# Attention's output stores and new-V loads issued by GpSimd, with reordered loads and a changed treatment of the last sequences

## What was changed

SyncE no longer stores attention's outputs and loads new V in its loop over the sequences: GpSimd does it, after the product for every second group (`new_columns`), from sequence 0 to 29. SyncE's loop now waits for one k_lo more, and issues the q load between the page numbers' register loads and the page loads. The first two new V and the last stores have semaphores of their own. The sums are inverted on VectorE for each sequence (`inverse_q`), and the transposes turn the inverses. For the last two sequences the new columns are scaled in the product that copies them, and GpSimd's product covers 512 columns in place of 544. Of the divisions only that of head 0 is left among the late sequences. The 32 small-weight loads follow the loop over `load_pair`. The diff, without the declarations of semaphores and of `inverse_q`:

```diff
@@ -209,6 +209,7 @@
         mask = sb("mask", [P, 2, KEYS])
         low = sb("low", [P, 4])
         total = sb("total", [P, HK * NB])
+        inverse_q = sb("inverse_q", [P, HK * NB])
         kt23 = sb("kt23", [P, 2, SLOTS, HK * PSIZE])
         kt = [kt01[:, 0], kt01[:, 1], kt23[:, 0], kt23[:, 1]]
         probs = sb("probs", [P, 2 * PER, KEYS])
@@ -384,11 +388,13 @@
                 sp.dma_start(w_raw[:, c:c + 1], wqkv[bass.ds(block_of(j), 1)].rearrange("o p n -> p o n"))\
                   .then_inc(s_wraw[c], 16)
 
-            def load_pages(b, c, first=0, few=NPP):
+            def load_pages(b, c, first=0, few=NPP, with_q=False):
 
                 _, page = nc.values_load_multi_w_load_instructions(
                     pages_all[0:1, bass.ds(b * NPP + first, few)], engines=[SP_ENGINE], min_val=0,
                     max_val=PAGES - 1)
+                if with_q:
+                    load_q(b - 1, (c + 1) % 2)
                 for j in range(few):
                     sp.dma_start(kt[c][:, first + j], kcache[bass.ds(page[j], 1)].rearrange("o d n -> (o d) n"))\
                       .then_inc(s_k[c], 16)
@@ -469,9 +475,9 @@
                 units(i)
             units(ITERS - 1)
 
-            def load_new_v(b, c):
-                sp.dma_start(vn[:, c], v_dram[bass.ds(b, 1)].rearrange("o f h s d -> (o h s) f d"))\
-                  .then_inc(s_vnew[c], 16)
+            def load_first_v(b):
+                sp.dma_start(vn[:, b], v_dram[bass.ds(b, 1)].rearrange("o f h s d -> (o h s) f d"))\
+                  .then_inc(s_vfirst[b], 16)
 
             for u in range(QK_UNITS, UNITS):
                 t, h, c = u % NT, u // NT - QK_BLOCKS, (u - QK_UNITS) % V_RING
@@ -490,17 +496,15 @@
             for c in range(V_RING):
                 sp.wait_ge(s_vstored[c], 16 * TB * (UNITS - QK_UNITS) // V_RING)
             for b in range(2):
-                load_new_v(b, b)
+                load_first_v(b)
             sp.wait_ge(s_qlo, 2)
             load_q(2, 0)
             for b in range(2, K_KEPT):
                 load_new_k(b, b)
                 load_pages(b, b)
-
-            def store_o(b, c):
-                sp.wait_ge(s_o, HALVES * (b + 1))
-                sp.dma_start(o_dram[bass.ds(b, 1)].rearrange("o d n -> (o d) n"),
-                             o_sb[:, c].rearrange("d k n -> d (k n)")).then_inc(s_ostored[c], 16)
+                if b == 2:
+                    sp.wait_ge(s_qlo, 4)
+                    load_q(3, 1)
 
             def load_wo(k, c):
                 sp.dma_start(wo_raw[c][:, :, :], wo[:, bass.ds(k * G, G), :]).then_inc(s_oin[c], 16)
@@ -519,16 +523,11 @@
                     b, c = TB * t + m, m % 2
                     if isinstance(t, int) and b < 2:
                         continue
-                    sp.wait_ge(s_klo, HK * (b - 1))
+                    sp.wait_ge(s_klo, HK * (b - 1) + 1)
                     if not isinstance(t, int) or b + 2 < NB:
-                        load_pages(b + 2, (m + 2) % K_KEPT)
+                        load_pages(b + 2, (m + 2) % K_KEPT, with_q=not isinstance(t, int) or b > 2)
                         load_new_k(b + 2, (m + 2) % K_KEPT)
-                    store_o(b - 2, c)
-                    if not isinstance(t, int) or b + 1 < NB:
-                        sp.wait_ge(s_qlo, 2 * b)
-                    sp.wait_ge(s_pvn, HALVES * (b - 1))
-                    load_new_v(b, c)
-                    if not isinstance(t, int) or b + 1 < NB:
+                    elif b + 1 < NB:
                         load_q(b + 1, 1 - c)
                     if isinstance(t, int) and b == NORMED:
                         for x in range(2):
@@ -552,24 +551,24 @@
             load_inverse(0, 0)
             sp.wait_ge(s_pv, PER * (GROUPS - UNITS_KEPT + 1))
             load_wo(0, 0)
-            store_o(NB - 2, 0)
+            sp.wait_ge(s_o, HALVES * (NB - 1))
+            sp.dma_start(o_dram[NB - 2], o_sb[:, 0].rearrange("d k n -> d (k n)")).then_inc(s_olast, 16)
             for f in range(HALVES):
                 sp.wait_ge(s_o, HALVES * (NB - 1) + f + 1)
                 heads = slice(f * PER, (f + 1) * PER)
                 sp.dma_start(o_dram[NB - 1, :, heads.start * P:heads.stop * P],
-                             o_sb[:, 1, heads].rearrange("d k n -> d (k n)")).then_inc(s_ostored[1], 16)
+                             o_sb[:, 1, heads].rearrange("d k n -> d (k n)")).then_inc(s_olast, 16)
                 if f == 0:
                     sp.wait_ge(s_klo, PAIRS)
                     load_wo(1, 1)
-                    for c in range(2):
-                        sp.wait_ge(s_ostored[c], 16 * NB // 2)
+                    sp.wait_ge(s_olast, 16 * 2)
                     load_heads(1, 1)
                     load_inverse(1, 1)
-            sp.wait_ge(s_ostored[1], 16 * (NB // 2 + 1))
+            sp.wait_ge(s_olast, 16 * 3)
 
             def load_pair(i):
                 for c in range(2):
-                    sp.wait_ge(s_onorm, HEADS * (i - 1) + G * (c + 1))
+                    sp.wait_ge(s_onorm, HEADS * (i - 1) + G * (c + 1) + 1)
                     load_inverse(2 * i + c, c)
                     sp.wait_ge(s_olo, HEADS * (i - 1) + G * (c + 1))
                     load_wo(2 * i + c, c)
@@ -582,6 +581,8 @@
             for c in range(2):
                 sp.wait_ge(s_x1out[c], 16 * NT // 2)
             sp.dma_start(res1[:, :, :], x1_dram.rearrange("(t p) n -> p t n", p=P)).then_inc(s_late, 16)
+            with sp.Fori(2, HK // 2) as i:
+                load_pair(i)
             sp.wait_ge(s_subject, 16)
             sp.wait_ge(s_w2blank, 1)
             for t in range(NT):
@@ -592,8 +593,6 @@
                     q = slice(SEQ * b, SEQ * b + SEQ)
                     sp.dma_start(w2_sb[q, t, q], w2[bass.ds(subj[b], 1)].rearrange("o c d -> (o c) d"))\
                       .then_inc(s_late2, 16)
-            with sp.Fori(2, HK // 2) as i:
-                load_pair(i)
             for t in range(NT):
                 sp.wait_ge(s_final, t + 1)
                 sp.dma_start(out[t * P:(t + 1) * P, :], res1[:, t]).then_inc(s_out, 16)
@@ -658,14 +657,28 @@
                 if fetch:
                     pool.wait_ge(s_rows, TB * t + y // HALVES + 1)
                     pool.wait_ge(s_pv, PER * (mine - UNITS_KEPT + 1))
+                through = x % HALVES == 0 and (isinstance(t, int) is False or HALVES <= k < HALVES * (NB - 1))
+                if through:
+                    pool.wait_ge(s_o, k)
+                    pool.wait_ge(s_pvn, k)
                 if after_start(k - 1):
                     pool.wait_ge(s_nt, k - 1)
-                if isinstance(t, int) and x * PER >= FIRST_LATE and t == NT - 1:
-                    pool.wait_ge(s_norm, PER * (x + 1) - FIRST_LATE)
-                pool.wait_ge(s_exp, PER * (k + 1))
+                late = x * PER - FIRST_LATE
+                if isinstance(t, int) and late >= 0 and t == NT - 1:
+                    pool.wait_ge(s_inv_late, late + PER)
+                    scale = inverse_late[:, late:late + PER].unsqueeze(2)
+                else:
+                    pool.wait_ge(s_exp, PER * (k + 1))
+                    scale = one[:, 0:1].unsqueeze(1)
                 columns = probs[:, x % 2 * PER:x % 2 * PER + PER, L:KEYS]
-                pool.tensor_tensor(new_p[:, x % 2], columns, one[:, 0:1].unsqueeze(1).to_broadcast([P, PER, PSIZE]),
-                                   ALU.mult).then_inc(s_newp, 1)
+                pool.tensor_tensor(new_p[:, x % 2], columns, scale.to_broadcast([P, PER, PSIZE]), ALU.mult)\
+                    .then_inc(s_newp, 1)
+                if through:
+                    b, c = TB * t + x // HALVES - 1, (x // HALVES - 1) % 2
+                    pool.dma_start(o_dram[bass.ds(b, 1)].rearrange("o d n -> (o d) n"),
+                                   o_sb[:, c].rearrange("d k n -> d (k n)")).then_inc(s_ostored[c], 16)
+                    pool.dma_start(vn[:, c], v_dram[bass.ds(b + 2, 1)].rearrange("o f h s d -> (o h s) f d"))\
+                        .then_inc(s_vnew[c], 16)
                 if rows:
                     rows_of(TB * t + z // HALVES, z // HALVES % 2)
                 if fetch:
@@ -685,8 +698,8 @@
 
                 x = n - FIRST_LATE
                 pool.wait_ge(s_inv_late, x + 1)
-                pool.tensor_tensor(probs[:, n % (2 * PER)], probs[:, n % (2 * PER)],
-                                   inverse_late[:, x:x + 1].to_broadcast([P, KEYS]), ALU.mult)\
+                main = probs[:, n % (2 * PER), 0:L]
+                pool.tensor_tensor(main, main, inverse_late[:, x:x + 1].to_broadcast([P, L]), ALU.mult)\
                     .then_inc(s_norm, 1)
 
             def late_group(x):
@@ -700,13 +713,10 @@
                             pool.wait_ge(s_pv, PER * (GROUPS - UNITS_KEPT))
                         if early % 2 == 1:
                             gather(1, 1, early // 2)
-                    else:
-                        if early == HK:
```

(45 more changed lines are left out.)

## What the kernel has to compute

```python
x = x + _L0_cond_ref(x, adapter ids, weight)          # a 512x512 weight per sequence
# layer 1: 32 query heads, 8 key heads, D = 128
q, k, v = projections of x; q, k = rope(rmsnorm(q)), rope(rmsnorm(k))
k_all = concatenate([k_cache[block_table], k]); v_all = concatenate([v_cache[block_table], v])
scores = where(valid, einsum('bqhd,bkhd->bhqk', q, k_all) * SCALE, -1e30)
o = einsum('bhqk,bkhd->bqhd', softmax(scores), v_all)
x = x + einsum('bse,de->bsd', o, Wo)
x = x + einsum('bct,bcd->bdt', x, weights[subjects])  # layer 2: a 32x32 weight per sequence
x = x + base(x) + lora(x)                             # layer 3: top 2 of 8 experts
```

## The kernel as it stood

| what | before |
|---|---|
| time, median of 3 runs | 1288.64 us |
| the profiled execution: its time, its span | 1282.67 us, 1280.8 us |
| busy: TensorE, VectorE, ScalarE, GpSimd | 1171.8, 834.3, 813.4, 665.8 us |
| GpSimd's gathers of V (L615) | 256, 286.3 us busy, 1118 ns each |
| GpSimd's divisions (L681) | 36, 85.0 us busy, 2386 ns each |
| load of q, issue to landing (median) | 7.4 us |
| TensorE busy in 520 to 620, and in 720 to 820 us | 96.52 and 99.95 us |
| small-weight loads in the chain of waits (L588, L593) | 1072.81 to 1101.95 us |
| the load of heads after them in the chain | 1103.31 us, 15.80 us long |

### Profiler output for the unedited kernel

The page is one execution under the profiler, slowest core; times in us unless marked ns, Lnnn a source line. Parts: engine busy times, 40 slices in busy tenths (PEclk is TensorE's granted clock), DMA queues, the critical chain, the costliest instruction groups (busy, mean ns, idle before and its releaser), DMA issues. The chain is left out here.

```text
span 1280.8 us, 27534 instructions
## 1 busy us (share of the span) xinstructions
PE 1171.8 (91%) x7914; PEld 1006.3 (79%) x7914; DVE 834.3 (65%) x1831; ACT 813.4 (64%) x1823; POOL 665.8 (52%) x650
## 2 busy tenths in 40 slices
PE   2799997799999699989999999999997799879998
PEld 1467676688878699989999899989997677667773
DVE  6567886688716577767777777767776546254552
ACT  2267686688837588878888888878885522122210
POOL 0366689988701355645556455555566755053300
PEclk9899999999999899999999999999998999989999
DMA  9999667555566799899898989889996476676001
GB/s 348 412 403 360 234 188 223 186 180 178 161 176 168 241 297 302 277 311 289 278 314 266 306 294 310 289 290 311 314 290 229 146 277 216 198 248 196 1 1 66
DMA packets 223008, 312.93 MB, mean 244 GB/s; under 512 B 20420, under 2 KB 184516, under 8 KB 213828
## 3 DMA queue, kind: packets, MB, share of 16 engines
q1 hardware_dynamic: 201570, 244.00, 57.2%
q0 software_dynamic: 20480, 67.13, 15.6%
q10 hardware_dynamic: 866, 0.79, 0.2%
HBM read 265.57 MB, written 46.27 MB: 243 GB/s over the span
## 5 line engine op out<-in xcount | busy, mean ns | idle before, releaser
L615 POOL DMA_INDIRECT vt<-vcache,v_now x256 | 286.3, 1118 | 70.6 <-issue 57.2
L1057 PE MATMUL o_ps<-probs_t,vt 128*128 128x128 f32 x2048 | 274.3, 278 | 0.7 <-issue 0.7
L1357 DVE CUSTOM_DVE_ANT_0 probs<-s_ps,mask 128x544 f32<-128x544 f32 x256 | 184.0, 719 | 127.7 <-issue 126.8
L1057 PEld LDWEIGHTS o_ps<-probs_t,vt 128*128 128x128 f32 x2048 | 252.7, 194 | 1.7 <-issue 0.9
L870 ACT ACTIVATE probs_t<-pt_ps 128x512 f32<-128x512 f32 x256 | 151.7, 593 | 82.5 <-PE pt_ps L1035 79.1
L888 ACT ACTIVATE probs<-probs,low 128x544 f32<-128x544 f32 x256 | 190.0, 742 | 0.1
L1314 DVE TENSOR_TENSOR k_lo<-kt,k_hi 128x544 fp32r<-128x544 f32 x256 | 185.6, 725 | 4.7 <-ACT k_hi L827 4.7
L1035 PE MATMUL pt_ps<-const,probs 128*128 128x128 f32 x1024 | 156.5, 276 | 28.1 <-ACT probs L888 21.1
L1020 PE MATMUL s_ps<-k_hi,q_hi 128*128 128x288 f32 (+1 forms) x512 | 170.4, 333 | 2.3 <-DVE low L1357 2.3
L827 ACT ACTIVATE k_hi<-kt 128x544 fp32r<-128x544 f32 x256 | 167.0, 653 | 0.0
L957 PE MATMUL proj_ps<-w_hi,x1t_hi 128*128 128x512 f32 x384 | 158.1, 412 | 5.1 <-ACT square L858 2.6
(11 more groups left out here) (117 smaller groups left out, 2209.4 us busy)
## 6 DMA issues: line engine op xcount, KB each, us to landing
kt<-kcache SPq DMA_DIRECT2D x512, 128.0 KB
w_sb<-w SPq DMA_DIRECT2D x33, 1024.0 KB, 11.7
w_raw<-wqkv SPq DMA_DIRECT2D x22, 1024.0 KB, 6.1
qk_scratch<-staged SPq DMA_DIRECT2D x80, 256.0 KB, 3.4
q_raw<-qk_scratch SPq DMA_DIRECT2D x32, 512.0 KB, 7.4
o_scratch<-o_sb SPq DMA_DIRECT2D x31, 512.0 KB
inv_b<-inv_scratch SPq DMA_DIRECT2D x8, 1920.0 KB, 11.4
o_raw<-o_scratch SPq DMA_DIRECT2D x7, 2048.0 KB, 11.5
```

What stands on the lines that cost most here:

```text
L615: pool.indirect_dma_start(vt[:, k, j], None, vcache.rearrange("r (f n) -> (r f) n", f=HALVES), bass.IndirectOffsetOnAxis(ap=v_now[:, c, f ...
L1057: last = pe.matmul(o_ps[:, h, 0:P], vt[:, f, j, h * D:(h + 1) * D], probs_t[:, n % 2, j * P:(j + 1) * P], start=(j == 0), stop=False)
L1357: dve.tensor_tensor_reduce(probs[:, n % (2 * PER)], scores_ps, mask[:, n // HK % 2], -SCALE, 3e38, ALU.add, ALU.min, low[:, n % 4:n % 4 + 1])\
```

## A guess before measuring

TensorE was taken as the limit, busy for nearly all of attention except where a transfer is late. Gains of 18 + 6 + 11 + 5 + 4 = 44 us, less 4 us of costs, gave 1248 us, between 1230 and 1270 us.

## Timing with the edit

The edit saved 3.5% of the run time.

The kernel after takes 1240.64 us, the median of 4 runs (1238.66 to 1247.34), beside 1288.34 us before (1280.86 to 1289.52): a ratio of 0.9651 with a 95% interval of 0.9599 to 0.9702.

A forecast was written before the change was run, and what follows sets the result against it.

The forecast's parts named there:

- The sum of gains: Whole kernel: 18 + 6 + 11 + 5 + 4 = 44 us gained, before 4 us off for costs.
- attention's terms: Attention: 18 us from TensorE's waits for exponentials and 6 us from the lower clock.
- the other two: Output projection, 11 us of wait and 5 us of clock; late sequences, 4 us.
- 18 us of waits: Attention: nearly all of TensorE's 21.1 us of waits for ScalarE's exponentials comes back, 18 us.
- 6 us of clock: Attention, 420 to 520 us: clock of 0.93 means 7 us of lost work, of which 6 counted as gain.
- The reading of the cause: Attention: exponential late because ScalarE stood 12.1 us before a q load, behind sixteen pages and waits for attention's output.
- 11 of wait: Output projection: 12.2 us wait for a head load issued after the 32 small-weight loads; moving these gains 11 us.
- 5 of clock: 1120 to 1160 us: clock of 0.84 means 6.4 us of lost work, of which 5 counted as gain.
- 4 us forecast: Late sequences: most divisions leave busy GpSimd, gaining 4 us of TensorE's 11.4 us of waits for its products.
- 4 us taken off: Costs: GpSimd's 60 issues, small reciprocals on VectorE and DMA engines already 0.89 busy, 4 us against the gains.
- the 5.5 us each with which the kernel would have become slower: Slower case, attention: issues holding GpSimd 5.5 us make values late, kernel 1313 us; chance of slower 0.07.

## Review

### Why the prediction was right

The main cause of the 47.7 us: before the change SyncE, which issues attention's loads and stores in program order, needed 18.4 us for a sequence (18.8 us in its loop, which handles four sequences a turn), more than the 18.2 us in which TensorE can work one off, and it had started attention behind. Whatever stood last in its queue came late. GpSimd's issue of the stores and new V takes SyncE's own time to 16.6 us, and the q loads ahead of the pages (a sequence's cached K, loaded in 16 pages) remove the first stall, which catching up can't mend. Attention fell from 574.9 to 545.4 us, 29.5 of the 43.8 us between the two traces; the output projection, where the small-weight loads no longer hold up a load of heads, gave 12.1 us, and the last two sequences 2.9 us. With 8 unused register loads for each sequence put into the new kernel, which moves no more data, SyncE's time rose to 19.6 us, attention to 585.9 us, and the kernel to 1278.45 us.

Point by point:

- **The time.** 1248 us was forecast, 1230 to 1270 as the range; 1240.64 us was measured. The sum of gains was 44 us less 4 us for costs, against 43.8 us between the traces. That 44 and 43.8 lie so close is luck: attention's terms were 5.5 us too small, the other two 3.9 and 1.1 us too large.
- **Attention: 18 us of waits and 6 us of clock forecast, 29.5 us measured.** The place was right: TensorE's 21.1 us of waits for exponentials fell to none, the clock in 420 to 520 us rose from 0.93 to 1.00. The clock's term was too small, since it counted that one stretch: 0.97 in 553 to 620 us and 0.98 in 820 to 900 us were 1.00 after the change, an estimated 2.0 and 1.6 us more. The reading of the cause was half right. The prediction said that the q load sat behind sixteen pages and behind waits for attention's output. The pages were there; the waits cost nothing, because in 442 to 900 us SyncE waited for no engine. Its own register loads, issues and loop turns filled the time. So the two parts of the change work in different ways, which the prediction did not keep apart: the order of the q loads alone, in the old kernel, gave 1274.36 us and 8.1 us of attention, with new V late in q's place (16.5 us of TensorE's waits); the stores and new V on GpSimd with the old order of q gave 1249.83 us and 16.7 us of attention, with one stall of 9.2 us left. Together they give 29.5 us, more than the 24.8 us of the two: each alone leaves a first stall (8.5 and 9.2 us) with a lower clock (0.83 in 440 to 470 us, 1.00 with both).
- **One late transfer or a late queue.** To read the 12.1 us wait for q as one slip would have been wrong: with the q load of sequence 3 alone sent out 30 us earlier the kernel took 1284.46 us, a ratio of 1.0001 to before, and new V (8.3 us) and the next q (4.1 us) were late instead.
- **The output projection: 16 us forecast (11 of wait, 5 of clock), 12.1 us measured.** The mechanism was right: with the 32 small-weight loads alone put back, the kernel took 1250.17 us and the projection 202.5 us in place of 188.7 us. The term was too large: TensorE's waits there fell by 9.7 us, from 19.7 to 10.0 us; of the longest one's 12.2 us nothing is left, but the shorter ones grew from 7.5 to 10.0 us, and the clock is 0.92 in 990 to 1020 us, 2.4 us of lost work at the projection's start, where it was 1.00 in the first 30 us before.
- **The late sequences: 4 us forecast, 2.9 us measured between the two traces.** Over all traces, the stretch took 56.8, 56.2 and 56.9 us in the three kernels that treat the last sequences in the old way and 53.9, 52.7, 51.1 and 52.5 us in the four that do so in the new one, 4.1 us less on average. TensorE's waits for GpSimd's two products there fell from 11.4 to 5.5 us; no run took this part of the change back alone. Part of the gain was given back: three divisions that had lain among the late sequences now run at the very start of the output projection, just as VectorE prepares its first head. GpSimd's and VectorE's rows there, after (start, us, line, operation; the bracket is the idle time before):

```profile
981.58 7.51 POOL L694 TENSOR_TENSOR o_raw<-o_raw,inv_b 128x960 f32<-128x960 f32 x3
```
```profile
984.26 2.77 DVE L1406 TENSOR_TENSOR o_lo<-o_raw,o_hi 128x1024 fp32r<-128x1024 f32 x1 [4.12 <-ACT wo_hi L920]
986.96 2.67 DVE L1410 TENSOR_TENSOR wo_lo<-wo_raw,wo_hi 128x512 fp32r<-128x512 f32 x1
...
990.16 1.21 DVE L1406 TENSOR_TENSOR o_lo<-o_raw,o_hi 128x1024 fp32r<-128x1024 f32 x1
991.29 0.68 DVE L1410 TENSOR_TENSOR wo_lo<-wo_raw,wo_hi 128x512 fp32r<-128x512 f32 x1
```

  The first two subtractions, while GpSimd divides, take 2.77 and 2.67 us; the same two of the next head, a few us later and with GpSimd idle, 1.21 and 0.68 us, as they did before the change (1.22 and 0.68 us). That is some 3.5 us at the first head, where TensorE now waits 5.4 us (1.8 us before). "GPSIMD Engine Reference" of the Trainium skill says under "Specifications" that GpSimd shares its SBUF interfaces with VectorE, with contention where a VectorE instruction has two SBUF inputs; the rows agree. That these 3.5 us would come back if the divisions waited was not tried.
- **The costs: 4 us taken off, none seen.** An issue holds GpSimd 0.61 us (store) and 0.76 us (new V), far from the 5.5 us each with which the kernel would have become slower, and GpSimd waits 165.6 us for exponentials in attention. The DMA engines' share rose from 0.89 to 0.96 in 420 to 520 us, and TensorE did not wait once.

### What to carry to other kernels

An engine that only issues transfers has a throughput of its own. Take its time for one round of the loop from the issue times of one transfer, less its waits, and set it beside the pace of the busiest engine; if it is the slower, moving one late transfer ahead only makes another late, and the cure is less work in that queue. Then put first what is wanted first, for the start, when the queue has not yet caught up.

### What the runs showed that was not expected

- SyncE's register loads cost nearly as much as its issues: eight unused ones raised its own time for a sequence from 16.6 to 19.6 us, some 0.37 us each, where the issue of a page takes 0.5 to 0.6 us and that of new K mostly 0.33 to 0.45 us.
- The margins are thin: with TensorE at 18.2 us a sequence, attention takes 574.9 us where SyncE needs 18.4 us, 545.4 us where it needs 16.6 us with its q loads first, and 585.9 us where it needs 19.6 us.
- VectorE's subtraction of 512 columns, both operands in SBUF, took 2.67 us while GpSimd divided and 0.68 us while it was idle.
- A turn of SyncE's loop cost it some 5 us, before and after the change: over 1 us for each of the turn's four sequences, beside the 1.8 us (18.4 less 16.6 us) that the whole change took off SyncE's time for one.
